# Two 128-token tiles of the shared expert's down product in one PSUM bank, and the last batch's transposes at another place in the queues

## Chip, cores and metric

One core of a Trainium2 chip runs the whole program: two transformer layers in one launch. The metric is device time in microseconds (us), from start to end of one execution.

## What is computed

The input is 4 batches of 512 tokens with 256 channels. Layer 0 is windowed attention and an int8 feed-forward block, layer 1 is causal attention and a mixture of experts, with a residual sum and a layer norm behind each of the four. The change lies in the mixture of experts:

```python
scores = sigmoid(x @ gate_w.T)                 # 16 experts
topv, topi = top_k(scores, 2)                  # two experts a token
y = (silu(x @ sw1.T) * (x @ sw3.T)) @ sw2.T    # shared expert, 352 inner columns
y += sum of weight * mlp(x, expert) over the two chosen experts
out = layernorm(x + y)
```

## The kernel before

Five engine programs, each an instruction queue written out by hand, run side by side and meet at semaphores. An engine takes its queue strictly in order, so a wait holds everything queued behind it on that engine. fp32 factors are split into a high part (copied by ACT) and a low part (subtracted by DVE), and a product is a sum over both parts.

Between the last attention step (it ends near 612 us) and the loop over expert tiles (from 695 us) lies the *shared stage*. All engines take part in it, and it holds three pieces of work:

- **The shared expert.** The 2048 tokens are 16 tiles of 128, four to a batch j. First a batch's tiles are turned: two PE transposes a tile (`turn_in`, L2383, called by `sh_input(j, t)` and, for the last batch, by `x3_input(t)`, which first waits for that tile's layer norm), ACT's high part (`turned_hi`, L1393), DVE's low part (`turned_lo`, L1749). Such a job takes PSUM bank 2 or 7 in turn, and waits until the low part of the job two before it is done. The jobs run in the order batch 0, 1, 3, 2. Then comes the up product of chunk c = 3j + m: the 352 inner columns are chunks of 128, 128 and 96, and `sh_upward(c)` (L2397) is 8 matmuls of 512 columns. It waits for `sh_h` >= c - 1, that is for DVE's multiply of chunk c - 2. Chunk c then passes ACT's SiLU (`shared_silu`, L1400), DVE's multiply (`shared_h`, L1758), ACT's high part (`shared_hi`, L1407) and DVE's low part (`shared_lo`, L1767). The results lie in a ring of 5 chunks, and so `shared_hi(c)` waits from chunk 5 on for the down products of the batch whose chunk it overwrites (`sh_down`, L1412). The down product of tile t (`sh_downward`, L2413) is 6 matmuls of 256 columns into half of bank 2 (even t) or 7 (odd t). It waits for all three low parts of its batch, and for the sum of tile t - 2. `shared_y(t)` (L1773) on DVE adds it to x.
- **Routing.** PE's `router` (L2029) and `count_of`, and DVE's `score_of`, `largest`, `largest_at`, `one_hot`, `choose` and `slots` (L1593 to L1633) give each token its two slots, batch by batch. POOL scatters the tokens into the slots (`scatter`, L866) and works out the layer norms' roots (`rstd_of`, L840); ACT applies the norm (`norm(2, t)`, L1211).
- **Placement.** DVE's `place_tiles`, `place_rows` and `place_ends` (L1778 to L1809) work out which expert owns which tile of slots. SP's loads of the slot tiles wait for the integer row numbers that `place_ends` writes (`owned`, L684).

The loop over 47 expert tiles (`run_steps`) starts on PE behind the last of the 16 sums (L2543) and is followed by the output norm.

```python
            pe.wait_ge(sh_y.sem, TT)
            run_steps(pe, tensor_step)
```

The orders around the change, before. PE (L2443 to L2475): up 2, the four tiles of batch 1, a count, up 3, the four tiles of batch 3, router, down 0 and 1, up 4, count, down 2 and 3, the four tiles of batch 2, up 5 to 8, down 4 to 7, up 9 to 11, down 8 to 15. On DVE (L1818 to L1881) and ACT (L1434 to L1463) the matching steps stand in like order; `place_ends` stands on DVE between the multiply and the low part of chunk 9.

Of the kernel before, what the change touches and what calls it, by code (L numbers as in the profile page):

```python
# [12 lines left out]
P = 128  # L13
# [140 lines left out]
def x3_job(t):  # L154
    return 2 * NT + t
# [119 lines left out]
def build(nc, x, wqkv0, wo0, sink, w_gate, w_up, w_down, s_gate, s_up, s_down,  # L275
# [27 lines left out]
    with ctx:  # L303
# [760 lines left out]
        def _(act):  # L1064
# [342 lines left out]
            def shared_hi(c):  # L1407
                n = CHUNKS[c % NC][1]
                act.wait_ge(sh_h.sem, c + 1)
                if c >= H_RING:  # L1410

                    act.wait_ge(sh_down.sem, NT * ((c - H_RING) // NC + 1))  # L1412
                act.activation(s_hT[0:n, c % H_RING, 0, :], s_h[0:n, c % 2, :], ACT.Copy).then_inc(sh_hhi.sem, 1)
# [22 lines left out]
            shared_hi(0)  # L1436
            norm(2, TT - NT)
            norm(2, TT - NT + 1)
            shared_hi(1)
            shared_in_hi(1, 0)  # L1440
            shared_in_hi(1, 1)
# [4 lines left out]
            shared_silu(2)  # L1446
            shared_hi(2)
            for t in range(NT):
                turned_hi(x3_job(t), xT[:, 0, :, t * P:(t + 1) * P])
# [13 lines left out]
            act.wait_ge(sh_down.sem, TT)  # L1463
# [42 lines left out]
        def _(dve):  # L1506
# [266 lines left out]
            def shared_y(t):  # L1773
                dve.wait_ge(sh_down.sem, t + 1)
                dve.tensor_tensor(out=y_all[:, t, :], in0=ps[:, (2, 7)[t % 2], 0:C], in1=x_all[:, t, 0:C],
                                  op=ALU.add).then_inc(sh_y.sem, 1)
# [48 lines left out]
            one_hot(B - 2)  # L1825
            norm(2, TT - NT + 2, 6)
            norm(2, TT - NT + 3, 6)
            choose(B - 2)
            shared_lo(0)
            shared_in_lo(1, 0)  # L1830
            shared_in_lo(1, 1)
            shared_lo(1)
            shared_in_lo(1, 2)
            shared_in_lo(1, 3)
            slots(B - 2, 5, 0)
            shared_h(2)
# [11 lines left out]
            shared_y(1)  # L1848
            slots(B - 1, 6, NT * E)
            dve.tensor_copy(count[:], ps[:, 6, 2 * NT * E:2 * NT * E + E]).then_inc(counts_in.sem, 1)  # L1850
            shared_y(2)
            shared_y(3)
# [15 lines left out]
            for t in range(NT, 2 * NT):  # L1868
                shared_y(t)
            shared_lo(8)  # L1870
            shared_h(9)
            place_ends()
# [4 lines left out]
            for t in range(2 * NT, 3 * NT):  # L1877
                shared_y(t)
            shared_lo(11)
            for t in range(3 * NT, TT):  # L1880
                shared_y(t)  # L1881
# [50 lines left out]
        def _(pe):  # L1932
# [480 lines left out]
            def sh_downward(t):  # L2413
                j = t // NT
                pe.wait_ge(sh_hlo.sem, (j + 1) * NC)
                if t == 0:
                    pe.wait_ge(xg_lo.sem, x3_job(NT - 1) + 1)
                if t == NT:
                    pe.wait_ge(xg_lo.sem, TT)
                if t >= 2:  # L2420
                    pe.wait_ge(sh_y.sem, t - 1)
                for m, (c0, n) in enumerate(CHUNKS):
                    for part in (0, 1):
                        ins = pe.matmul(ps[:, (2, 7)[t % 2], 0:C], s_hT[0:n, (j * NC + m) % H_RING, part, t % NT * P:(t % NT + 1) * P],
                                        sw2_sb[0:n, m, :], start=(m + part == 0), stop=(m == NC - 1 and part == 1))
                ins.then_inc(sh_down.sem, 1)
# [20 lines left out]
            count_of(B - 2, 5, 0, False)  # L2447
            sh_upward(3)
            for t in range(NT):
                x3_input(t)  # L2450
# [4 lines left out]
            sh_downward(1)  # L2455
            sh_upward(4)
            count_of(B - 1, 6, NT * E, True)
            sh_downward(2)
            sh_downward(3)
            pe.wait_ge(sh_y.sem, NT)  # L2460
# [6 lines left out]
            for t in range(NT, 2 * NT):  # L2467
                sh_downward(t)
# [3 lines left out]
            for t in range(2 * NT, 3 * NT):  # L2472
                sh_downward(t)
            for t in range(3 * NT, TT):
                sh_downward(t)  # L2475
# [67 lines left out]
            pe.wait_ge(sh_y.sem, TT)  # L2543
# [58 lines left out]
```

## Time and profile before

| | |
|---|---|
| median of 3 runs | 820.29 us (817.08 to 820.93) |
| the profiled execution | 820.18 us |
| its span in the profile | 818.1 us |
| shared stage, end of attention to first expert tile | about 612 to 695 us |
| expert tiles | about 695 to 780 us |
| mean granted TensorE clock | 0.93 |

The times of trace rows are us from the start of the span; 2.1 us of the execution lie around it. PE is the matmul engine, PEld its weight loads, DVE the vector engine, ACT the scalar engine, POOL GpSimd, SP the engine that issues most transfers. PEclk is the granted clock as a share of 2.4 GHz: 0.50 is the lower of its two levels. Rows carry lines of the kernel: `L2424` is the down product, `L2409` the up product, `L2387` a transpose, `L2033` the router, `L1764` the multiply, `L1413` and `L1770` a chunk's high and low part, `L1775` the sum, `L1802` the start of `place_ends`. A timeline row merges instructions of one line that follow each other; its duration runs from the first one's start to the last one's end. The ends of matmuls are modelled.

### The profile page before, as it was taken

What the parts mean: (1) busy time and instruction counts of PE and PEld (TensorE: products, weight loads), DVE (VectorE), ACT (ScalarE), POOL (GpSimd) and SP (SyncE); (2) the same over time, 40 slices, a digit from 0 to 9 for tenths busy, and PEclk for the clock granted to TensorE, in tenths of its full rate; (3) what the DMA queues carried; (4) which work ended last, traced back from release to release, by engine and by line L of the source; (5) the groups of instructions that cost most, each with busy time, mean ns of one, the idle gap of its engine ahead of it and who ended that gap; (6) DMA issues with size and microseconds to landing.
All of it is one profiled execution on the core that took longest, in us unless ns stands there. A gap on an engine that the chain in (4) does not pass through costs nothing.

```text
span 818.1 us, 13820 instructions
## 1 busy us (share of the span) xinstructions
PE 682.1 (83%) x4513; PEld 510.5 (62%) x4513; DVE 514.6 (63%) x1202; ACT 443.3 (54%) x929; POOL 491.7 (60%) x734
## 2 busy tenths in 40 slices
PE   6178889698888997787998988997986777999967
PEld 3166556465467886665665655664655656889956
DVE  2666676576465445376666756685746575899925
ACT  3346765565663653626777656554654432666514
POOL 5948787777757776955538457466467640355520
PEclk9599999899999998899999989998999697999989
DMA  5695483553270001263636635785455410344463
GB/s 169 195 281 135 122 196 90 138 141 77 78 124 8 1 1 64 90 118 113 176 87 174 170 72 142 183 184 149 126 177 150 121 52 27 104 150 157 143 225 116
DMA packets 55885, 102.82 MB, mean 126 GB/s; under 512 B 9796, under 2 KB 23880, under 8 KB 54696
## 3 DMA queue, kind: packets, MB, share of 16 engines
q1 hardware_dynamic: 42928, 73.09, 35.1%
q0 software_dynamic: 8416, 23.30, 10.0%
q10 hardware_dynamic: 4472, 5.54, 2.1%
q8 instruction: 38, 0.62, 0.4%
q14 instruction: 31, 0.25, 0.1%
HBM read 49.60 MB, written 45.01 MB: 116 GB/s over the span
## 4 chain that ended last, share of the span: by engine, by line
PE 49%; POOL 18%; DVE 12%; issue 10%; ACT 7%; DMA 4%; ACTq 1%; SPq 0%; POOLq 0%; DVEq 0%
PE ps L2121 5%; PE ps L2078 5%; PE ps L2518 5%; PE ps L2104 4%; PE ps L1953 4%; POOL prob L862 3%; PE ps L1974 3%; POOL fT L912 3%; PE ps L2535 3%; DVE negmax L1545 3%; PE ps L2245 3%; POOL rstd L846 2%; DVE den L1553 2%; PE ps L2228 2%; PE ps L2100 2%
## 5 line engine op out<-in xcount | busy, mean ns | idle before, releaser
L1545 DVE TENSOR_REDUCE negmax<-ps 128x2 fp32r<-128x512 f32 (+4 forms) x304 | 186.5, 625 | 116.7 <-PE ps L2078 113.4
L2078 PE MATMUL ps<-kT,qT 127*128 127x192 f32 (+5 forms) x512 | 159.7, 381 | 0.0
L1201 ACT ACTIVATE prob<-ps 128x512 f32<-128x512 f32 (+1 forms) x192 | 94.6, 524 | 68.9 <-PE ps L2104 67.6
L862 POOL TENSOR_SCALAR_AFFINE_SELECT prob<-prob 128x512 f32<-128x512 f32 (+1 forms) x192 | 112.7, 614 | 0.0
L2078 PEld LDWEIGHTS ps<-kT,qT 127*128 127x128 f32 (+1 forms) x512 | 98.5, 206 | 2.7
L1054 POOL DMA_INDIRECT token_y<-ys_sb,y_row x47 | 45.0, 958 | 71.7 <-DVE ys_sb L1908 71.1
L1197 ACT ACTIVATE prob<-ps 128x384 f32<-128x384 f32 (+1 forms) x128 | 65.2, 548 | 40.1 <-PE ps L2100 39.2
L2121 PE MATMUL ps<-prob,v_aug 128*32 128x256 f32 (+4 forms) x1024 | 79.7, 420 | 5.1 <-POOL prob L862 3.5
L2104 PE MATMUL ps<-qT,kT 128*128 128x512 f32 (+3 forms) x256 | 76.1, 355 | 7.0 <-ACT prob L1201 6.8
L857 POOL TENSOR_TENSOR carry_p<-neg_half 128x1 f32<-128x1 f32 x80 | 16.3, 204 | 92.1 <-ACT prob L1201 73.9
L2071 PE MATMUL ps<-band,ident_b 128*128 128x384 bf16 (+1 forms) x128 | 48.5, 379 | 25.8 <-DMA kT<-stack_k 19.0
L2104 PEld LDWEIGHTS ps<-qT,kT 128*128 128x128 f32 x256 | 47.9, 200 | 33.1 <-ACT prob L1201 21.4
L2100 PE MATMUL ps<-qT,kT 128*128 128x384 f32 (+1 forms) x128 | 52.9, 420 | 14.9 <-ACT prob L1197 10.3
L1553 DVE RECIPROCAL den<-den 128x128 f32<-128x128 f32 x64 | 58.8, 932 | 5.2 <-DMA den<-turned_o 5.2
L1214 ACT ACTIVATE x_all<-x_all,shift,rstd 128x256 f32<-128x256 f32 x48 | 28.1, 599 | 58.3 <-POOL shift L849 58.3
L2074 PE MATMUL ps<-causal_q,ident_b 128*128 128x128 bf16 (+2 forms) x176 | 45.8, 260 | 14.4 <-DVE negmax L1545 14.0
L814 POOL TENSOR_TENSOR rope_sb<-raw_sb,rot 128x512 f32<-128x512 f32 x28 | 36.0, 1284 | 35.3 <-ACT raw_sb L1126 17.4
L1531 DVE TENSOR_TENSOR rope_sb<-rope_sb,swap_sb 128x512 f32<-128x512 f32 x28 | 30.5, 1089 | 38.5 <-POOL swap_sb L816 38.5
L1677 DVE SCALAR_TENSOR_TENSOR fuse_sb<-ps,su_sb,gate_sb 128x512 f32<-128x512 f32 x32 | 23.9, 745 | 42.3 <-ACT gate_sb L1293 19.4
L912 POOL TENSOR_TENSOR fT<-fuse_sb,fT 128x512 fp32r<-128x512 f32 x32 | 41.6, 1304 | 14.2 <-ACT fT L1301 14.2
L1974 PE MATMUL ps<-xh,wqkv_s 128*128 128x512 f32 x168 | 45.9, 412 | 3.5 <-DVE xh L1524 3.5
L2228 PE MATMUL ps<-xF,wu_sb 128*128 128x512 f32 x128 | 37.5, 418 | 10.7 <-DVE fuse_sb L1677 10.7
(241 smaller groups left out, 1608.3 us busy)
## 6 DMA issues: line engine op xcount, KB each, us to landing
stack_q<-hi_sb SPq DMA_DIRECT2D x16, 512.0 KB, 2.9
turned_o<-oT SPq DMA_DIRECT2D x32, 256.0 KB, 2.1
stack_k<-hi_sb SPq DMA_DIRECT2D x12, 512.0 KB, 3.6
qT<-stack_q SPq DMA_DIRECT2D x16, 384.0 KB, 4.7
qT<-stack_q SPq DMA_DIRECT2D x32, 192.0 KB, 4.6
kT<-stack_k SPq DMA_DIRECT2D x32, 192.0 KB, 5.0
xs_sb<-slot_x SPq DMA_DIRECT2D x47, 129.0 KB, 2.1
w_sb<-in_w POOLq DMA_DIRECT2D x16, 352.0 KB, 3.4
```

Source lines behind the costliest of these rows:

```text
L862: ins = pool.affine_select(out=sel, in_=sel, compare_op=ALU.is_ge, fill=0.0, base=base, pattern=[[0, GH], [sign, hi_q - lo_q]], channel_mu ...
L912: pool.tensor_tensor(out=fT[:, 1, m, :], in0=fuse_sb[:, n % 2, :], in1=fT[:, 0, m, :].bitcast(F32), op=ALU.subtract).then_inc(f_lo.sem, 1)
L1197: act.activation(prob0[:, part % PROB_BUFS, heads, off:off + q], ps[:, bank, 0:2 * q].rearrange("p (h q) -> p h q", h=2), ACT.Exp, scale=S ...
L1201: act.activation(prob1[:, part % PROB_BUFS, i % GH, 0:cols], ps[:, bank, 0:cols], ACT.Exp, scale=SCALE).then_inc(exped[1].sem, 1)
L1545: dve.tensor_reduce(out=negmax[:, g % 2, t, j * m:(j + 1) * m], in_=ps[:, k % 2, 0:m * n].rearrange("p (h n) -> p h n", n=n), axis=AX.X, o ...
L1553: dve.reciprocal(den[l][:, c % 2, at], den[l][:, c % 2, at]).then_inc(inverted[l].sem, 1)
L1974: ins = pe.matmul(ps[:, bank, :], wqkv_s[l][:, w_part, k, c0:c0 + P], xh[:, a, k, :], start=(i + k == 0), stop=(i == 2 and k == KC - 1))
L2078: ins = pe.matmul(dst[:, jj, :], qT[l][r][0:RAW_ROWS[l], k if l == 0 else k % 2, t * P:(t + 1) * P], kT0[r][0:RAW_ROWS[0], k0:k0 + n] if l ...
L2100: ins = pe.matmul(ps[:, bank, 0:2 * n].rearrange("p (h n) -> p h n", h=2), kT0[r][:, kt * P:(kt + 1) * P], qT0[r][:, h % 2 * 2:h % 2 * 2 + ...
L2104: ins = pe.matmul(ps[:, bank, col:col + n], kT1[r][:, key_at(h), kt * P:(kt + 1) * P], qT1[r][:, h // 2, q0:q0 + n], start=True, stop=True ...
L2121: ins = pe.matmul(ps[32 * j:32 * j + 32, 4, q0:q0 + n], v_aug[l][:, v_tile(b * NT + kt), head, :], prob[l][:, part % PROB_BUFS, j, off:off ...
L2228: ins = pe.matmul(ps[:, bank + n % 2, :], w[:, k, m * P:(m + 1) * P], xF[b % 2][:, part, k, :], start=(part + k == 0), stop=(part == 1 and ...
```

## The change

- The down product is made for a pair of tiles (2 pair and 2 pair + 1): 12 matmuls, the two tiles side by side in one bank, bank 2 for even pairs and 7 for odd. There is one semaphore step a pair, and one DVE sum of 512 columns in place of two of 256.
- A pair waits for the sum of the pair two before it, where a tile waited for the tile two before it.
- On PE the last batch's tiles 0 and 1 are turned ahead of up 3, tiles 2 and 3 stay behind it. On ACT the high parts of batch 1's tiles 0 and 1 move ahead of the last batch's norms, and those of the last batch's tiles 0 and 1 ahead of chunk 2's.
- On DVE the low parts of batch 1's tiles 0 and 1 move up between the norms' sums, `one_hot` of batch 2 moves behind those, `shared_lo(1)` behind batch 1's low parts, and `slots` of batch 2 behind the multiply of chunk 2. `place_ends` moves from behind the multiply of chunk 9 to ahead of it.

```diff
@@ -1409,7 +1409,7 @@
-                    act.wait_ge(sh_down.sem, NT * ((c - H_RING) // NC + 1))
+                    act.wait_ge(sh_down.sem, NT // 2 * ((c - H_RING) // NC + 1))
                 act.activation(s_hT[0:n, c % H_RING, 0, :], s_h[0:n, c % 2, :], ACT.Copy).then_inc(sh_hhi.sem, 1)
@@ -1434,19 +1434,21 @@
             shared_hi(0)
+            shared_in_hi(1, 0)
+            shared_in_hi(1, 1)
             norm(2, TT - NT)
...
             shared_hi(1)
-            shared_in_hi(1, 0)
-            shared_in_hi(1, 1)
             norm(2, TT - NT + 2)
...
             shared_silu(2)
+            turned_hi(x3_job(0), xT[:, 0, :, 0:P])
+            turned_hi(x3_job(1), xT[:, 0, :, P:2 * P])
             shared_hi(2)
-            for t in range(NT):
-                turned_hi(x3_job(t), xT[:, 0, :, t * P:(t + 1) * P])
+            turned_hi(x3_job(2), xT[:, 0, :, 2 * P:3 * P])
+            turned_hi(x3_job(3), xT[:, 0, :, 3 * P:4 * P])
             shared_silu(3)
@@ -1460,7 +1462,7 @@
             act.wait_ge(*slotted.at(B - 1, 1))
-            act.wait_ge(sh_down.sem, TT)
+            act.wait_ge(sh_down.sem, TT // 2)
@@ -1770,10 +1772,11 @@
-            def shared_y(t):
-                dve.wait_ge(sh_down.sem, t + 1)
-                dve.tensor_tensor(out=y_all[:, t, :], in0=ps[:, (2, 7)[t % 2], 0:C], in1=x_all[:, t, 0:C],
-                                  op=ALU.add).then_inc(sh_y.sem, 1)
+            def shared_y(pair):
+                at = slice(2 * pair, 2 * pair + 2)
+                dve.wait_ge(sh_down.sem, pair + 1)
+                dve.tensor_tensor(out=y_all[:, at, :], in0=ps[:, (2, 7)[pair % 2], :].rearrange("p (t c) -> p t c", c=C),
+                                  in1=x_all[:, at, 0:C], op=ALU.add).then_inc(sh_y.sem, 1)
@@ -1822,18 +1825,18 @@
             norm(2, TT - NT + 1, 5)
-            one_hot(B - 2)
+            shared_in_lo(1, 0)
+            shared_in_lo(1, 1)
             norm(2, TT - NT + 2, 6)
             norm(2, TT - NT + 3, 6)
+            one_hot(B - 2)
             choose(B - 2)
             shared_lo(0)
-            shared_in_lo(1, 0)
-            shared_in_lo(1, 1)
-            shared_lo(1)
             shared_in_lo(1, 2)
             shared_in_lo(1, 3)
+            shared_lo(1)
+            shared_h(2)
             slots(B - 2, 5, 0)
-            shared_h(2)
             for t in range(NT):
@@ -1845,11 +1848,9 @@
             shared_y(0)
-            shared_y(1)
             slots(B - 1, 6, NT * E)
             dve.tensor_copy(count[:], ps[:, 6, 2 * NT * E:2 * NT * E + E]).then_inc(counts_in.sem, 1)
-            shared_y(2)
-            shared_y(3)
+            shared_y(1)
             shared_lo(3)
@@ -1865,20 +1866,20 @@
             shared_h(8)
-            for t in range(NT, 2 * NT):
-                shared_y(t)
+            shared_y(2)
+            shared_y(3)
             shared_lo(8)
+            place_ends()
             shared_h(9)
-            place_ends()
             shared_lo(9)
...
             shared_h(11)
-            for t in range(2 * NT, 3 * NT):
-                shared_y(t)
+            shared_y(4)
+            shared_y(5)
             shared_lo(11)
-            for t in range(3 * NT, TT):
-                shared_y(t)
+            shared_y(6)
+            shared_y(7)
@@ -2410,19 +2411,21 @@
-            def sh_downward(t):
-                j = t // NT
+            def sh_downward(pair):
+                j = 2 * pair // NT
                 pe.wait_ge(sh_hlo.sem, (j + 1) * NC)
-                if t == 0:
+                if pair == 0:
                     pe.wait_ge(xg_lo.sem, x3_job(NT - 1) + 1)
-                if t == NT:
+                if pair == NT // 2:
                     pe.wait_ge(xg_lo.sem, TT)
-                if t >= 2:
-                    pe.wait_ge(sh_y.sem, t - 1)
-                for m, (c0, n) in enumerate(CHUNKS):
-                    for part in (0, 1):
-                        ins = pe.matmul(ps[:, (2, 7)[t % 2], 0:C], s_hT[0:n, (j * NC + m) % H_RING, part, t % NT * P:(t % NT + 1) * P],
-                                        sw2_sb[0:n, m, :], start=(m + part == 0), stop=(m == NC - 1 and part == 1))
+                if pair >= 2:
+                    pe.wait_ge(sh_y.sem, pair - 1)
+                for side in (0, 1):
+                    at = slice((2 * pair + side) % NT * P, ((2 * pair + side) % NT + 1) * P)
+                    for m, (c0, n) in enumerate(CHUNKS):
+                        for part in (0, 1):
+                            ins = pe.matmul(ps[:, (2, 7)[pair % 2], side * C:(side + 1) * C], s_hT[0:n, (j * NC + m) % H_RING, part, at],
+                                            sw2_sb[0:n, m, :], start=(m + part == 0), stop=(m == NC - 1 and part == 1))
                 ins.then_inc(sh_down.sem, 1)
@@ -2445,34 +2448,32 @@
             count_of(B - 2, 5, 0, False)
+            x3_input(0)
+            x3_input(1)
             sh_upward(3)
-            for t in range(NT):
-                x3_input(t)
+            x3_input(2)
+            x3_input(3)
             pe.wait_ge(xg_lo.sem, x3_job(NT - 1) + 1)
...
             sh_downward(0)
-            sh_downward(1)
             sh_upward(4)
             count_of(B - 1, 6, NT * E, True)
-            sh_downward(2)
-            sh_downward(3)
-            pe.wait_ge(sh_y.sem, NT)
+            sh_downward(1)
+            pe.wait_ge(sh_y.sem, NT // 2)
             for t in range(NT):
...
             sh_upward(8)
-            for t in range(NT, 2 * NT):
-                sh_downward(t)
+            sh_downward(2)
+            sh_downward(3)
             sh_upward(9)
...
             sh_upward(11)
-            for t in range(2 * NT, 3 * NT):
-                sh_downward(t)
-            for t in range(3 * NT, TT):
-                sh_downward(t)
+            for pair in range(4, TT // 2):
+                sh_downward(pair)
@@ -2540,7 +2541,7 @@
             pe.wait_ge(w2_in.sem, 16 * E // 4)
-            pe.wait_ge(sh_y.sem, TT)
+            pe.wait_ge(sh_y.sem, TT // 2)
             run_steps(pe, tensor_step)
```

## Rows read from the trace of the kernel before

**Rows 1.** The page, busy time, share of span, instructions of each engine

```profile
PE 682.1 (83%) x4513; PEld 510.5 (62%) x4513; DVE 514.6 (63%) x1202; ACT 443.3 (54%) x929; POOL 491.7 (60%) x734
```

**Rows 2.** Chain that ended last, 612 to 696 us: start us, us, what

```profile
686.00 1.99 PE ps L2424 x12
...
688.07 0.64 ACT s_hT L1413
...
689.48 5.13 PE ps L2424 x24
...
694.63 0.43 DVE y_all L1775
...
695.31 0.42 PE ps L2509 x2
```

**Rows 3.** Timeline of PE from 667 us: start, us, what [idle before <-releaser]

```profile
667.02 2.10 PE L2409 MATMUL ps<-xgT,sw_sb 128*96 128x512 f32 x8 [2.08 <-DVE s_h L1764]
668.96 1.60 PE L2424 MATMUL ps<-sw_sb,s_hT 128*128 128x256 f32 x12
672.76 2.29 PE L2424 MATMUL ps<-sw_sb,s_hT 128*128 128x256 f32 x12 [2.21 <-DVE y_all L1775]
674.86 6.67 PE L2409 MATMUL ps<-xT,sw_sb 128*128 128x512 f32 x24
```

**Rows 4.** Timeline of DVE from 671 us, columns as in rows 3

```profile
671.61 0.68 DVE L1764 TENSOR_TENSOR s_h<-ps,s_act 96x512 f32<-96x512 f32 x1
672.21 0.74 DVE L1775 TENSOR_TENSOR y_all<-ps,x_all 128x256 f32<-128x256 f32 x2
...
678.49 0.69 DVE L1764 TENSOR_TENSOR s_h<-ps,s_act 128x512 f32<-128x512 f32 x1 [1.99 <-ACT s_act L1405]
679.10 0.93 DVE L1802 TENSOR_TENSOR past_rows<-past,jump 128x752 f32<-128x752 f32 x1
...
682.25 0.69 DVE L1770 TENSOR_TENSOR s_hT<-s_h,s_hT 128x512 fp32r<-128x512 f32 x1
...
684.85 0.68 DVE L1764 TENSOR_TENSOR s_h<-ps,s_act 96x512 f32<-96x512 f32 x1
```

**Rows 5.** Timeline of ACT from 675 us, columns as in rows 3

```profile
675.15 0.63 ACT L1413 ACTIVATE s_hT<-s_h 96x512 fp32r<-96x512 f32 x1 [5.05 <-PE ps L2424]
```

**Rows 6.** Windows: stretch, its us, PE, PEld, DVE, ACT, POOL busy, PEclk, DMA, GB/s

```profile
632.00:634.00 2.00, 0.00 (x0) 0.00 (x0) 1.85 (x10) 1.27 (x3) 1.62 (x4) 1.00 1.13 250
...
638.00:640.00 2.00, 1.75 (x4) 1.47 (x5) 1.71 (x6) 0.31 (x2) 1.60 (x2) 0.50 0.60 196
...
668.00:670.00 2.00, 2.00 (x14) 1.72 (x13) 1.97 (x5) 1.13 (x3) 0.00 (x0) 1.00 0.05 19
...
674.00:676.00 2.00, 2.00 (x8) 1.81 (x8) 0.84 (x3) 0.63 (x1) 0.00 (x0) 0.50 0.00 0
```

**Rows 7.** Timeline of SP, its queue, from 682 us, columns as in rows 3

```profile
682.73 16.61 SPq L681 DMA_DIRECT2D xs_sb<-slot_x  x6
```

**Rows 8.** Timeline of PE from 635 to 658 us, columns as in rows 3

```profile
635.58 1.00 PE L2387 MATMUL ps<-ident,x_all 128*128 128x128 f32 x4 [4.16 <-DVE xgT L1751]
...
638.25 3.78 PE L2409 MATMUL ps<-xgT,sw_sb 128*128 128x512 f32 x8 [1.42 <-DVE xgT L1751]
...
645.26 4.46 PE L2033 MATMUL ps<-gw_s,xT 128*128 128x16 f32 x24 [0.93 <-DVE xT L1751]
...
652.27 2.38 PE L2409 MATMUL ps<-xgT,sw_sb 128*128 128x512 f32 x8
...
657.08 0.66 PE L2387 MATMUL ps<-ident,x_all 128*128 128x128 f32 x4 [0.52 <-DVE y_all L1775]
```

**Rows 9.** Timeline of ACT from 636 us, columns as in rows 3

```profile
636.54 0.60 ACT L1214 ACTIVATE x_all<-x_all,shift,rstd 128x256 f32<-128x256 f32 x1 [1.35 <-POOL shift L849]
```

**Rows 10.** Timeline of DVE from 637 to 651 us, columns as in rows 3

```profile
637.44 0.76 DVE L1751 TENSOR_TENSOR xgT<-ps,xgT 128x256 fp32r<-128x256 f32 x2 [0.99 <-ACT xgT L1395]
...
650.07 0.37 DVE L1596 TENSOR_SCALAR score<-score 128x64 f32<-128x64 f32 x1 [3.67 <-ACT score L1390]
```

## Prediction

> **What bounds the kernel now.** I began with the page: PE is busy for 83% of the span [rows 1], but that is a mean over stages, and the change touches only the shared stage. The chain of waits for that stage comes next. Its last links [rows 2] are down products (L2424), the high part of chunk 11 (L1413), down products again, a sum on DVE (L1775), and then the first transposes of the expert loop at 695.31. So the loop starts when this chain ends, and a us taken from the chain is a us off the kernel, if nothing else holds the loop back. SP does not: it issues the first load of slot tiles at 682.73 [rows 7], 12.6 us ahead of the loop.
>
> PE's timeline shows the knot in the chain. Down 4 and 5 run from 668.96 to 670.56; down 6 starts only at 672.76, after 2.21 us of waiting for DVE's sum of tile 4 [rows 3]. That sum starts at 672.21, right behind the multiply of chunk 8 [rows 4]: DVE was busy with placement. ACT's high part of chunk 8 then waits until 675.15 for down 7 [rows 5], though its input was ready at 671.61 + 0.68 = 672.29. And up 9 starts at 674.86 instead of 670.6. On top of that PE, having idled, gets the lower clock: 1.00 in 668 to 670, 0.50 in 674 to 676 [rows 6].
>
> **The tail, with pairs.** I lay out the new queues from up 8 on, in the times of before, and shift them afterwards by what the front gives. Up 8 starts at 667.02 and hands over at 668.96, so an up product at the full clock costs 1.94 [rows 3]. Twelve matmuls of a down product cost 1.60 there; 24 in a row I take as 3.1.
>
> - PE: pairs 2 and 3 go into two free banks, so pair 3 no longer waits for a sum: 668.96 to 672.1. Up 9 to 674.0 (it needs the multiply of chunk 7, long done), up 10 to 676.0 (chunk 8's multiply is done at 672.29). Up 11 needs chunk 9's multiply.
> - DVE: behind chunk 8's multiply come two sums of 512 columns. The trace of before has no such sum. The nearest rows are the multiply, which also reads 512 fp32 columns from PSUM and as many from SBUF, 0.68, and two sums of 256 back to back, 0.74 [rows 4]. I take 0.69, with 0.6 and 0.8 as bounds; over eight pairs that is worth 1.1 us at most either way, and less on the path. So: sums to 673.6, low part of chunk 8 to 674.2 (its high part waits now for pair 3 at 672.1, and so only for its own input at 672.3, and is done at 673.0).
> - `place_ends` costs 682.25 - 679.10 = 3.15 [rows 4] and is now ahead of chunk 9's multiply: 674.2 to 677.35. It used to run while ACT worked on chunks 9 and 10; now it runs while PE does up 9 and 10. What is queued behind it pays: chunk 9's multiply, ready for it at about 674.7, ends at 678.0, and up 11 on PE waits for that (676.0 to 678.0 idle).
> - Then the chain alternates, 0.64 for a high part and 0.69 for a low part or a multiply [rows 2, 4]: high 9 to 678.65, low 9 679.3, multiply 10 680.0, high 10 680.65, low 10 681.3, multiply 11 682.0. Before, that last one ended at 684.85 + 0.68 = 685.53. ACT's SiLUs of chunks 10 and 11 fall into the gaps.
> - PE: up 11 to 680.0, pairs 4 and 5 to 683.1. Here high part 11 waits for pair 5, as it waited before for down 11 until 688.07 [rows 2]: to 683.75. DVE does the sum of pair 5 meanwhile, low part 11 is done at 684.5.
> - Pairs 6 and 7 to 687.6, the last sum to 688.3, and 0.24 later (the step from 695.07 to 695.31 in [rows 2]) the loop's first transposes at 688.5.
>
> Against 695.31 the tail gives 6.8 us. Of these 2.0 come from the last 24 matmuls, 5.13 us at the lower clock before [rows 2] and 3.1 now; I expect the full clock there: PE's longest idle stretch from 667 on is 2.0 us, with 7 us of unbroken work ahead of it, where before it waited 2.21 us after 1.6 us of down products [rows 3] and 1.5 us again right ahead of the last ones (687.99 to 689.48 [rows 2]). No transfer is moved; the loads of slot tiles are issued some 5 us sooner, along with `place_ends`, and all scatters have been issued by then.
>
> The Trainium skill (VectorE: DVE Perf Modes, section "The TRN2 errata") speaks of a fixed cost for each instruction, 120 cycles at 0.96 GHz beside one cycle a column where the source is PSUM; by its figures I estimate 0.66 for a sum of 512 columns and 0.78 for two of 256. By the page the eight pairs would thus save 1.0 us of DVE, by the rows 0.4, because the second small sum starts before the first has ended.
>
> **The front.** Before, the four tiles of batch 1 stand still for long: PE has nothing from 631.4 until 635.58 [rows 6, 8], as ACT's high parts of tiles 0 and 1 are queued behind two norms. The new order lets those two through at once. But tiles 2 and 3 of batch 1 still stand behind the norm of tile 15, at 636.54 on ACT [rows 9], which POOL's roots decide; DVE's sums for it come up to 0.4 later now, because two low parts (0.76 [rows 10]) go ahead of them and only `one_hot` out of the way. So up 3 does not start sooner: its last low parts are again those of 637.44 [rows 10], and two turned tiles go ahead of it (four transposes, 0.66 at 657.08 [rows 8], partly beside the low parts). I take 0.4 later than 638.25; 0 and 0.8 are the bounds.
>
> Behind up 3, PE needed 645.26 - (638.25 + 3.78) = 3.23 us for two rounds of turning [rows 8]; now one round is left, half of that, 1.6. The router thus starts 1.6 - 0.4 = 1.2 sooner. The scores follow it on DVE (at 650.07 before [rows 10]), and so do pair 0, up 4 (652.27), the count, pair 1. The pair's sum comes only when both its tiles are done, 0.69 behind them, and batch 2's tiles at 657.08 wait for it as before for the sum of tile 3 [rows 8]. Of the 1.2 I keep 0.8: part of it falls into work at the lower clock [rows 6], where work done sooner is done slower. Bounds: 0, if all of it is lost so, and 2.2, if the router (4.46 us) stays at the full clock for the time by which it starts sooner. From there to chunk 8's multiply the chain is DVE's queue, which the change leaves alone, and passes 0.8 on.
>
> **Sum.** 6.8 + 0.8 = 7.6 us off the profiled execution's 820.18: 812.6. That execution lies 0.1 under the median of the runs, 820.29, so I predict 812.7.
>
> **Rivals.**
> - *The clock falls again in the tail.* PE has gaps at 676.0 and 683.1, 2.0 and 1.4 us; a gap of that size stands ahead of the fall at 674 [rows 3, 6]. The last pairs then cost 5.13 again, which gives 814.7; pairs 4 and 5 too, 816.7. For it: the gaps. Against it: the unbroken work ahead of the first of them. Chance 0.22. The Trainium skill (TensorE: Matmul & The Clock Gate, section "HAM oscillation") also says that gaps of idle put the clock back and sustained work raises it; the trace agrees, with 0.50 after the 2.21 us.
> - *The front loses.* Up 3 is the head of the whole stage; if DVE's later norm sums cost 0.8 there and the round saved on PE only becomes waiting for the routing, the front gives 0 and the time is 813.5. Chance 0.08.
> - *The gain stays in the stage.* If the loop is held by something other than the last sum (slot loads, expert weights), or if `place_ends` ahead of chunk 9 costs the tail what the pairs give, the time stays near 819. For it: three engines wait behind `place_ends`. Against it: it hides behind up 9 and 10 but for 2.0 us, and SP's row. Chance 0.08.
> - *Slower: the lower clock through the whole tail.* If PE is at 0.50 from up 8 to the last pair, an up product costs 3.8 (8 matmuls in 3.78 at 638.25 [rows 8]) and two pairs 5.13: up 8 to 670.8, pairs to 676.0, up 9 and 10 to 683.5, up 11 to 687.3, pairs to 692.4, high and low part 11 to 693.8, pairs to 698.9, loop at 699.9. That is 4.6 later than before, 824.9. It decides from the point where the first two up products and the pairs between them all fall at the lower level. Against it: PE is fuller than before in just this stretch, and the clock was 1.00 in 668 to 670 [rows 6]. Chance 0.05.
>
> The forecast itself has the remaining 0.57.
>
> **How the numbers follow.** The forecast's own range is 811 to 814.5, from the bounds of the front and of the sums. The rival of the clock reaches to 816.7. So 810.3 to 816.9 leaves out the two last rivals and a little at the lower end: 0.16. A difference of 0.5%, 4.1 us, is about what a measurement of this kernel can tell from none. Faster than 816.2: forecast, losing front and most of the clock's case, 0.83. Within 0.5%: the rest of the clock's case and the gain that stays, 0.12. Slower: 0.05.
>
> **What the next profile would show.** Right: no wait of L2424 for the sum between pairs 2 and 3; high part 8 on ACT within 1 us of its multiply; up 9 at about 671; the loop's first transposes near 687.7; L1775 eight times at about 0.69. The front is right if the router starts near 644 and up 3 not before 638.2. Wrong: the clock at 0.50 in the last pairs, more than 2.5 us of PE idling ahead of up 11, or a first transpose of the loop that waits for a load instead of for the sum.

## The result, and the profile after

| | before | after |
|---|---|---|
| median of 20 runs of each | 818.68 us (815.89 to 825.02) | 811.83 us (808.77 to 818.33) |
| the profiled execution, its span | 820.18, 818.1 us | 809.51, 807.4 us |
| mean granted clock in it | 0.93 | 0.93 |

The ratio of the times is 0.9933, with an interval of 0.9913 to 0.9952: by the ratio the change takes 5.5 us (3.9 to 7.1) off 818.7, while the two medians lie 6.85 us apart. Faster was forecast, 7.6 us of it, and 812.7. The time came out closer than the gain, because the kernel before, at 820.29 over 3 runs, lies at 818.68 over 20; that part is luck.

The page's first line shows eight DVE instructions fewer than in [rows 1], 1194 for 1202: eight sums of 512 columns for sixteen of 256.

```profile
PE 679.6 (84%) x4513; PEld 507.6 (63%) x4513; DVE 513.2 (64%) x1194; ACT 443.7 (55%) x929; POOL 492.3 (61%) x734
```

PE's timeline of the changed kernel follows (columns as in [rows 3]; the up product is now L2410, the down product L2427, a transpose L2388, the router L2034, the multiply L1766, the sum L1778).

```profile
604.65 1.51 PE L1954 MATMUL ps<-gw_s,xo 128*128 128x16 f32 x12
613.26 3.75 PE L2410 MATMUL ps<-xgT,sw_sb 128*128 128x512 f32 x8 [0.49 <-DVE xgT L1753]
...
619.88 3.76 PE L2410 MATMUL ps<-xgT,sw_sb 128*128 128x512 f32 x8
627.60 2.01 PE L2410 MATMUL ps<-xgT,sw_sb 128*96 128x512 f32 x8
...
637.31 3.76 PE L2410 MATMUL ps<-xgT,sw_sb 128*128 128x512 f32 x8
...
642.86 2.85 PE L2034 MATMUL ps<-gw_s,xT 128*128 128x16 f32 x24 [0.93 <-DVE xT L1753]
...
653.30 0.66 PE L2388 MATMUL ps<-ident,x_all 128*128 128x128 f32 x4 [0.78 <-DVE y_all L1778]
...
663.17 2.09 PE L2410 MATMUL ps<-xgT,sw_sb 128*96 128x512 f32 x8 [2.00 <-DVE s_h L1766]
665.10 3.03 PE L2427 MATMUL ps<-sw_sb,s_hT 128*128 128x256 f32 x24
667.97 3.87 PE L2410 MATMUL ps<-xT,sw_sb 128*128 128x512 f32 x16
674.04 2.09 PE L2410 MATMUL ps<-xT,sw_sb 128*96 128x512 f32 x8 [2.20 <-DVE s_h L1766]
675.97 3.02 PE L2427 MATMUL ps<-sw_sb,s_hT 128*128 128x256 f32 x24
680.50 3.14 PE L2427 MATMUL ps<-sw_sb,s_hT 128*128 128x256 f32 x24 [1.50 <-DVE s_hT L1772]
684.62 0.63 PE L2510 MATMUL ps<-ident,xs_sb 128*128 128x128 f32 x4 [0.99 <-DVE y_all L1778]
```

Where [rows 3] had 2.21 us of waiting for a sum between down 5 and 6, pairs 2 and 3 are 24 matmuls in a row from 665.10, and up 9 follows at 667.97, 4.80 us after up 8's start (7.84 before). A new wait stands ahead of up 11: 2.20 us for chunk 9's multiply. The last 24 down products take 3.14 us (5.13 in [rows 2]). From up 8 to the loop it is 21.45 us, where it was 28.29.

The chain of waits of the same kernel (start us, us, what) tells what sets this stretch now: DVE, from the multiply of chunk 8 through two sums, a low part, the eight steps of `place_ends` and the multiply of chunk 9.

```profile
667.83 0.60 DVE s_h L1766
668.43 1.20 DVE y_all L1778 x2
669.63 0.60 DVE s_hT L1772
670.23 0.86 DVE past_rows L1805
...
673.00 0.27 DVE repeat_to L1812
673.29 0.70 DVE s_h L1766
674.04 2.09 PE ps L2410 x8
```

DVE's timeline shows the same work with whole durations, two large sums 1.28 us, one 0.69, and 3.14 us from the start of `place_ends` to the multiply behind it:

```profile
668.35 1.28 DVE L1778 TENSOR_TENSOR y_all<-ps,x_all 128x512 f32<-128x512 f32 x2
...
670.15 0.93 DVE L1805 TENSOR_TENSOR past_rows<-past,jump 128x752 f32<-128x752 f32 x1
...
673.29 0.69 DVE L1766 TENSOR_TENSOR s_h<-ps,s_act 128x512 f32<-128x512 f32 x1
...
683.67 0.69 DVE L1778 TENSOR_TENSOR y_all<-ps,x_all 128x512 f32<-128x512 f32 x1 [0.74 <-PE ps L2427]
```

ACT's high part of chunk 8, which [rows 5] had waiting for a down product, now waits only for its own multiply and starts 0.04 us after it (668.43), as its row in ACT's timeline shows:

```profile
668.47 0.64 ACT L1413 ACTIVATE s_hT<-s_h 96x512 fp32r<-96x512 f32 x1 [2.21 <-DVE s_h L1766]
```

The windows of this profile (columns as in [rows 6]) have the clock at 1.00 through the tail:

```profile
668.00:672.00 4.00, 3.84 (x18) 2.80 (x16) 3.97 (x7) 1.23 (x2) 0.00 (x0) 1.00 0.00 0
...
680.00:684.00 4.00, 3.14 (x24) 2.93 (x24) 1.46 (x3) 0.27 (x1) 0.00 (x0) 1.00 0.00 0
```

The two profiled executions differ by 10.7 us, more than the code does. 3.73 of them lie ahead of the change: the gate's first 12 matmuls on the attention output (L1954, L1953 before) come at 604.65 here and at 608.38 before, behind unchanged code. I therefore measure all kernels from this row: the *first half*, from it to the first transposes of batch 2 (653.30 here), and the *second half*, from there to the loop's first transposes (684.62). (Where an expectation speaks of the front, it is from up 2 to batch 2's transposes, and the tail is from up 8 to the loop.) Here is PE's timeline of the kernel before at the start of the first half, up 0 behind the gate's row:

```profile
608.38 1.51 PE L1953 MATMUL ps<-gw_s,xo 128*128 128x16 f32 x12
616.77 2.10 PE L2409 MATMUL ps<-xgT,sw_sb 128*128 128x512 f32 x8 [0.94 <-DVE xgT L1751]
```

| kernel | first half | second half | sum | median us (runs) | ratio to before |
|---|---|---|---|---|---|
| before, first profile | 48.70 | 38.23 | 86.93 | 818.68 (20) | |
| before, second | 48.66 | 36.61 | 85.27 | 817.65 (1) | |
| changed, first | 48.65 | 31.32 | 79.97 | 811.83 (20) | 0.9933 (0.9913 to 0.9952) |
| changed, second | 48.68 | 33.99 | 82.67 | 816.36 (1) | |
| pairs alone | 48.94 | 33.93 | 82.87 | 817.60 (12) | 0.9991 (0.9957 to 1.0025) |
| moves alone | 48.48 | 36.88 | 85.36 | 816.81 (12) | 0.9982 (0.9950 to 1.0013) |
| waits of before on pairs | 46.44 | 37.12 | 83.56 | 817.85 (12) | 0.9997 (0.9974 to 1.0020) |
| placement back | 47.73 | 33.46 | 81.19 | 813.78 (12) | 0.9925 (0.9895 to 0.9954) |
| front back | 48.93 | 34.12 | 83.05 | 814.40 (12) | 0.9941 (0.9912 to 0.9970) |
| fillers on PE | 46.22 | 31.37 | 77.59 | 809.44 (6) | 0.9892 (0.9853 to 0.9931) |
| tiles first | 47.71 | 32.21 | 79.92 | 810.86 (11) | 0.9919 (0.9894 to 0.9944) |
| placement split | 46.28 | 29.03 | 75.31 | 810.64 (8) | 0.9919 (0.9882 to 0.9957) |
| tiles first, placement split | 45.87 | 32.00 | 77.87 | 811.06 (6) | 0.9869 (0.9830 to 0.9909) |
| the same, count later | 44.95 | 31.65 | 76.60 | 811.52 (6) | 0.9873 (0.9836 to 0.9910) |

Ratios are to runs of the kernel before in the same batch (medians 818.4 to 821.2). They use fast runs alone, which leaves out one of pairs alone, 825.16 us. Each profile is of one execution: of the fastest run of pairs alone, of the waits of before on pairs and of the placement split, of the slowest of tiles first and of both together. The sums of the stage are not medians.

### The profile page after: what moved, and what is told of

It is laid out like the page before. It is cut to its first block, busy times and chain, and to the rows that moved or that the text cites. A ratio compares the mean times of both kernels' runs of the same rounds, so it can differ in the third digit from the quotient of the medians.

```text
span 807.4 us, 13803 instructions
## 1 busy us (share of the span) xinstructions
PE 679.6 (84%) x4513; PEld 507.6 (63%) x4513; DVE 513.2 (64%) x1194; ACT 443.7 (55%) x929; POOL 492.3 (61%) x734
## 4 chain that ended last, share of the span: by engine, by line
PE 50%; POOL 17%; DVE 12%; issue 9%; ACT 7%; DMA 5%; ACTq 1%; SPq 0%; POOLq 0%; DVEq 0%
PE ps L2122 5%; PE ps L2079 5%; PE ps L2519 5%; PE ps L1954 5%; PE ps L2105 4%; POOL prob L862 3%; PE ps L1975 3%; POOL fT L912 3%; DVE negmax L1547 3%; PE ps L2536 3%; DVE den L1555 3%; PE ps L2246 3%; PE ps L2101 2%; POOL rstd L846 2%; PE ps L2410 2%
## 5 line engine op out<-in xcount | busy, mean ns | idle before, releaser
L2072 PE MATMUL ps<-band,ident_b 128*128 128x384 bf16 (+1 forms) x128 | 48.4, 378 | 25.6 <-DMA kT<-stack_k 18.8
L2229 PE MATMUL ps<-xF,wu_sb 128*128 128x512 f32 x128 | 37.5, 417 | 10.7 <-DVE fuse_sb L1679 10.7
```

The source lines that it names most:

```text
L2072: pe.matmul(dst, ident_b[:], band[:, m0:m0 + n].unsqueeze(1).to_broadcast([P, mh, n]), start=True, stop=False, skip_group_check=True)
```

## The experiments

The theory: the gain comes from the pairs, because a pair finds a free bank and PE no longer waits for a sum; the moves in the front give about 1 us; the placement's move is neutral. The rivals: the moves make the gain, or each part makes its own share.

Three diffs serve the first kernels. (a) puts the front's order back, here PE's part (ACT's and DVE's likewise); (b) puts the placement back; (c) puts the waits of before on the pairs.

(a)

```diff
-            x3_input(0)
-            x3_input(1)
             sh_upward(3)
-            x3_input(2)
-            x3_input(3)
+            for t in range(NT):
+                x3_input(t)
```

(b)

```diff
-            place_ends()
             shared_h(9)
+            place_ends()
             shared_lo(9)
```

(c)

```diff
-                if pair >= 2:
-                    pe.wait_ge(sh_y.sem, pair - 1)
+                if pair >= 1:
+                    pe.wait_ge(sh_y.sem, pair)
```

**Pairs alone**: the changed kernel with (a) and (b).

> Pairs alone, all queue orders as before. Two stretches are read from each profile: the front, from up 2's first matmul to batch 2's first transposes (28.1 us before, 25.7 after), and the tail, from up 8's first matmul to the loop's first transposes (28.3 before, 21.5 after). Theory A (the tail's gain is the waits that pairs remove: pair 3 for a sum, high part 8 for the down products; the place of the row placement is neutral; the front is a gain of its own): tail 21.5 +- 1, front 28.1 +- 1, time 812 (6.8 us under before). Rival B (the tail's gain needs the placement ahead of chunk 9): tail 24 or more, time 815 or more. Rival C (most of the gain is the front): time 816 or more. Every stretch can carry up to 2 us more or less where the granted clock changes level elsewhere.

**Moves alone**: the kernel before with (a) and (b) reversed.

> The moves alone (transposes, low parts, placement ahead of chunk 9), down products and sums tile by tile as before. Theory A: front 25.7 to 27.3 (the router at the full or at the lower clock), tail 26 to 28.3 as the waits for sums stay, time 814.3 to 817. Rival B: tail 25 or less. Rival C: time 813 or less.

**Waits of before on pairs**: the changed kernel with (c), so that each pair waits for the sum of the pair right before it. That is somewhat stricter than before, where down 6 waited for the sum of tile 4 alone.

> The changed kernel, but a pair waits for the sum of the pair just before it, as if there were one bank. This brings back the wait for a sum without bringing back the small sums. Front and tail as for the earlier runs (changed kernel: 25.7 and 21.5). Theory A (PE's wait for the sums is what the tail of before lost): pair 3 starts 2.6 later, chunk 8's high part and all behind it some 2, and pairs 5 and 7 wait again: tail 24.5 to 26, time 815 to 817. Rival D (DVE's queue with the placement in it sets the tail, and the wait for sums hides beside it): tail 22.5 or less, time 812 to 813.5.

With (c) the whole gain is gone, 0.9997, and so is the short second half: 37.12 us. PE's timeline of that kernel has the waits for sums between the pairs of a batch back, 2.50, 1.17 and 0.88 us:

```profile
670.27 1.67 PE L2427 MATMUL ps<-sw_sb,s_hT 128*128 128x256 f32 x12 [2.50 <-DVE y_all L1778]
...
687.61 1.67 PE L2427 MATMUL ps<-sw_sb,s_hT 128*128 128x256 f32 x12 [0.88 <-DVE y_all L1778]
```

Its time, 817.85, lies a little above the 815 to 817 expected. The moves alone give 0.9982, no difference that can be told, with a second half of 36.88. So the free bank is needed, and half as many sums do not make the gain: the kernel with (c) has the large sums too. The four profiles without a free bank have second halves of 36.6 to 38.2, the ten with one 29.0 to 34.1.

But pairs alone missed the 812 that I expected: 0.9991 over 12 runs. Its profile is of its fastest run (812.4) and has the short second half, 33.93. The record has the mean granted clock of each run: 0.935 to 0.939 in its four fastest (812.4 to 815.0), 0.917 to 0.930 in the other eight (816.7 to 825.2). Where in the kernel their clock was lower stands in no trace. So over the runs the free bank without either move shows no gain, and with one of them (the next two kernels) it does: that the gain needs a move beside the free bank is a rival which these runs do not refute, and this stays open. In the profile the cost of leaving the placement where it was is plain. PE's row of the last 24 down products has a wait of 2.99 us for chunk 11's low part ahead of it, and they run at the lower clock:

```profile
681.02 5.49 PE L2425 MATMUL ps<-sw_sb,s_hT 128*128 128x256 f32 x24 [2.99 <-DVE s_hT L1770]
```

**Placement back**: the changed kernel with (b) alone.

> The changed kernel with the row placement put back between multiply and low part of chunk 9. Theory A: front 25.7, tail 21.5 +- 0.7 (it hides equally well in both places), time as the changed kernel, 811.8 +- 1. Rival B: tail 24 or more, time 814 or more.

**Front back**: the changed kernel with (a) alone.

> The changed kernel with the transposes, low parts and routing of the front in the old order. Theory A: front 28.1, tail 21.5, time 812.6 to 814.2 (the front is worth 0.8 to 2.4). Rival C: time 816 or more. If the front is worth nothing: time 811.8.

Each of them keeps the gain, 0.9925 and 0.9941, and neither can be told from the changed kernel. From up 8 to the loop, though, they took 23.54 and 22.99 us, where 21.5 was expected of both. With the placement back, PE again waits 3.00 us there and loses the clock:

```profile
680.72 4.53 PE L2427 MATMUL ps<-sw_sb,s_hT 128*128 128x256 f32 x24 [3.00 <-DVE s_hT L1772]
```

So moving `place_ends` splits one wait of 3 us into two, 2.20 ahead of up 11 and 1.50 ahead of the last pairs, 0.7 us more in all, and the last pairs then keep the higher clock (1.4 us against this row): they take 3.14 us in all five profiles that have the free bank and `place_ends` whole ahead of chunk 9's multiply, and 5.49 and 4.53 in the two with the placement back. No interval resolves what is left of that in the time.

**Fillers on PE**: nothing is left out; 18 matmuls of 512 bf16 columns, of which nothing is read, keep PE busy in its two idle stretches ahead of up 3 (2.43 and 2.29 us in the changed kernel); up 3 had the lower clock there.

```diff
             pe.wait_ge(*summed[2].ge(last + 2))
+            for _ in range(9):
+                pe.matmul(ps[:, 5, :].rearrange("p (a n) -> p a n", a=NT), ident_b[:],
+                          ident_b[:].unsqueeze(1).to_broadcast([P, NT, P]), start=True, stop=True)
             count_of(B - 2, 5, 0, False)
+            pe.wait_ge(*summed[2].ge(TT))
+            for _ in range(9):
+                pe.matmul(ps[:, 6, :].rearrange("p (a n) -> p a n", a=NT), ident_b[:],
+                          ident_b[:].unsqueeze(1).to_broadcast([P, NT, P]), start=True, stop=True)
```

> The changed kernel with 18 filling matmuls of 512 bf16 columns, 9 ahead of and 9 behind the count of batch 2, in banks that are free there, where PE idles twice for 2.3 us ahead of up 3. Theory E (the idling ahead of up 3 puts the front at the lower clock, and that is most of what is left there): up 3 takes 2.1 in place of 3.8, down pair 0 1.6 in place of 2.8, front 22.5 to 23.5, time 809 to 810.5. Rival: the fillers delay the count and the transposes, or the clock falls all the same: front 25 or more, time 812 or more.

The first part came as asked: up 3 ran at the full clock, 2.10 us. But the router then fell to the lower one, 4.27 for 2.85, as PE's timeline shows, and from up 2 to batch 2's transposes it was 25.60, as without fillers (25.70), where 22.5 to 23.5 was expected. The time, 809.44, does lie in the range expected, but not by the way that was argued for: the first half of this profile, 46.22, is shorter nearly all ahead of up 2, where no filler stands. Whether the fillers gain anything stays open, as the interval of the ratio overlaps that of the changed kernel.

```profile
637.65 2.10 PE L2410 MATMUL ps<-xgT,sw_sb 128*128 128x512 f32 x8
...
641.69 4.27 PE L2034 MATMUL ps<-gw_s,xT 128*128 128x16 f32 x24 [0.93 <-DVE xT L1753]
```

**Tiles first**: batch 1's tiles 2 and 3 ahead of the last two norms, on ACT and (not shown) on DVE.

```diff
             shared_hi(1)
-            norm(2, TT - NT + 2)
-            norm(2, TT - NT + 3)
             shared_in_hi(1, 2)
             shared_in_hi(1, 3)
+            norm(2, TT - NT + 2)
+            norm(2, TT - NT + 3)
```

> The changed kernel with the high parts of batch 1's tiles 2 and 3 ahead of the norms of tiles 14 and 15 on ACT, and their low parts right behind those norms' sums on DVE. The prediction said that up 3 stays where it was because these tiles wait behind the norm of tile 15. Theory A: up 3 starts 6.2 to 6.7 after up 2 in place of 9.7, the router 10.5 to 12 in place of 15.3, front 21 to 23, time 807 to 809.5. Rival: the routing of batch 2 that is now later on DVE, or POOL's scatters, take the place: front 24.5 or more, time 811 or more.

Up 3 came 7.57 us after up 2 (9.71 in the changed kernel), later than expected. From up 2 to batch 2's transposes it took 24.76 (25.70): one us only. Batch 2's count, queued on PE ahead of up 3, now waited 3.09 us for DVE's `choose` (2.43 in the changed kernel):

```profile
640.64 0.19 PE L2044 MATMUL ps<-chosen,tri 128*128 128x64 bf16 x1 [3.09 <-DVE chosen L1619]
```

**Placement split**: `place_ends` in three pieces, behind the multiplies of chunks 9, 10 and 11, each a length that fits into a wait for ACT; chunk 11's low part goes ahead of the sum of pair 5.

```diff
-            place_ends()
             shared_h(9)
+            place_ends(0)
             shared_lo(9)
             shared_h(10)
+            place_ends(1)
             shared_lo(10)
             shared_h(11)
+            place_ends(2)
             shared_y(4)
-            shared_y(5)
             shared_lo(11)
+            shared_y(5)
```

> The changed kernel with the row placement in three pieces, behind the multiplies of chunks 9, 10 and 11, where DVE would wait for ACT, and the low part of chunk 11 ahead of the sum of pair 5. Theory A: up 11 follows up 10 without a gap, the last pairs start 2 sooner, tail 19 to 20, time 809.5 to 810.5. Rival F: the gap only moves to the front of the last pairs, where the clock then falls (as with the placement put back): tail 21.5 or more, time 812 or more.

The wait ahead of up 11 is gone in PE's timeline: up 9 to 11 are 24 matmuls in a row. From up 8 to the loop it took 19.10 us for 21.45, as expected; the time, 0.9919, can't be told from the changed kernel's.

```profile
669.55 5.71 PE L2415 MATMUL ps<-xT,sw_sb 128*128 128x512 f32 x24
675.10 3.03 PE L2432 MATMUL ps<-sw_sb,s_hT 128*128 128x256 f32 x24
679.72 3.14 PE L2432 MATMUL ps<-sw_sb,s_hT 128*128 128x256 f32 x24 [1.59 <-DVE s_hT L1772]
```

**Both, and both with the count later**: the last two together; then batch 2's count behind the last batch's transposes as well (and its slots on DVE likewise).

```diff
-            pe.wait_ge(*summed[2].ge(last + 2))
-            count_of(B - 2, 5, 0, False)
             x3_input(0)
...
             x3_input(3)
+            pe.wait_ge(*summed[2].ge(last + 2))
+            count_of(B - 2, 5, 0, False)
```

> The third chunk's tiles 2 and 3 turned ahead of batch 3's last two norms (as in the run with tiles first) and the placement in three pieces (as in the run with it split), together. If the two ends of the stage are independent: from up 2 to batch 2's first transposes 24.6 to 25.6 us (24.76 and 25.69 in those runs, 25.70 in the changed kernel), from up 8 to the loop 19 to 20 (19.10, against 21.45), the whole 53.5 to 55.5 against 57.0, and the time 1.5 to 3.5 us under the changed kernel's 811.8, so 808.3 to 810.3. Rival: the end of the stage runs at the higher clock only where the front left it rested or busy in a certain way, so that a front moved again brings the lower clock back into the last pairs: tail 21 to 23, whole 56 to 58, time 811 to 813.

> The kernel with both, and batch 2's count on TensorE queued behind the last batch's transposes and not ahead of them, with its slots on VectorE behind the last batch's low parts. If the count, which waited for VectorE's choose, was what held up 3 in the run with tiles first (up 3 at 7.57 us after up 2, the count's wait 3.09 ahead of it): up 3 at 5.9 to 6.5, the router at 10.5 to 12 (12.73 there), from up 2 to batch 2's transposes 22.5 to 24, tail 19 to 20, the time 806.5 to 809. Rival: ScalarE's norms and high parts set it, in their queue, and the count only waited beside them: up 3 at 7.2 to 7.7, router 12.4 to 13, front 24.5 to 25.5, and the time that of the kernel with both. A third outcome, the clock: the router comes sooner but at the lower clock (4.3 to 4.5 us against 2.85), and the front gives 1 us less than the first case says.

The times stand at 811.1 and 811.5, no lower than with either part alone. (The ratios, 0.9869 and 0.9873, are to a kernel before that ran at 821.2 in this batch. By them the two would beat the changed kernel by 0.6%, with intervals just apart; the medians don't show it, and the changed kernel did not run in this batch, so this stays open.) From up 8 to the loop the two took 22.16 and 21.76 us, not 19 to 20, as the rival with the clock had it; that the moved front is what brought the lower clock back is not shown by one profile of each. With both, it was 26.52 us from up 2 to batch 2's transposes, not 24.6 to 25.6, and the last 24 down products fell to the lower clock, 4.63 us, behind a wait of 1.60, the same wait but for 0.01 behind which they took 3.14 in the kernel with the placement split:

```profile
683.26 4.63 PE L2432 MATMUL ps<-sw_sb,s_hT 128*128 128x256 f32 x24 [1.60 <-DVE s_hT L1772]
```

The count was not what held up 3, either. With it out of the way up 3 came 8.04 us after up 2 and not at 5.9 to 6.5: PE's transposes of the last batch wait for low parts of batch 1 instead, 2.59 us, and behind them up 3 takes 3.76, at the lower clock. That is later than the rival's 7.2 to 7.7, too.

```profile
635.71 1.09 PE L2393 MATMUL ps<-ident,x_all 128*128 128x128 f32 x4 [2.59 <-DVE xgT L1753]
```

**The same code again**: both kernels unchanged, for a second profile.

> The kernel before once more, for a second profile of the same code. If the lengths of the stage belong to the code: from up 2 to batch 2's first transposes 27.5 to 28.5 us (28.11 in the first profile), from up 8 to the loop's first transposes 27.5 to 29 (28.29), with the lower clock again in the last 24 down products (5.0 to 5.5). Rival, that a single profile's clock sets them: either one comes out more than 1.5 us from the first profile.

> The changed kernel once more. If the lengths of the stage belong to the code: front 25.4 to 26 us (25.70), the router at the higher clock (2.8 to 3.2), tail 21.2 to 23 (21.45), with the last 24 down products at 3.0 to 3.2. Rival, that a single profile's clock sets them: router 4.2 to 4.6 and front 26.8 to 27.5, or the last down products above 4.2 and the tail 22.5 to 24.

From up 8 on, the kernel before took 26.74 us (28.29 first) and the changed one 22.97 (21.45); from up 2 to batch 2's transposes 29.33 (28.11) and 25.70 (25.70). The tail of the kernel before is 1.55 us off its first profile, as the rival had it, that of the changed one 1.52. (One more run of the kernel before in this batch, without a profile, took 822.82 us.) Second profile of the changed kernel, PE's timeline:

```profile
608.98 1.50 PE L1954 MATMUL ps<-gw_s,xo 128*128 128x16 f32 x12
617.57 3.75 PE L2410 MATMUL ps<-xgT,sw_sb 128*128 128x512 f32 x8 [0.49 <-DVE xgT L1753]
...
659.71 7.39 PE L2410 MATMUL ps<-xgT,sw_sb 128*96 128x512 f32 x24
668.68 2.07 PE L2410 MATMUL ps<-xgT,sw_sb 128*96 128x512 f32 x8 [1.58 <-DVE s_h L1766]
670.59 3.04 PE L2427 MATMUL ps<-sw_sb,s_hT 128*128 128x256 f32 x24
...
679.54 2.71 PE L2410 MATMUL ps<-xT,sw_sb 128*96 128x512 f32 x8 [2.21 <-DVE s_h L1766]
682.05 3.98 PE L2427 MATMUL ps<-sw_sb,s_hT 128*128 128x256 f32 x24
687.53 3.14 PE L2427 MATMUL ps<-sw_sb,s_hT 128*128 128x256 f32 x24 [1.50 <-DVE s_hT L1772]
```

The waits are the same as in the first, 2.21 and 1.50. The clock is not: up 11 takes 2.71 for 2.09 and the pairs behind it 3.98 for 3.02, 1.5 us. In the kernel before the clock moved too (PE's timeline of its second profile): its wait between down 5 and 6 was 0.69, as the lower clock stretched the work ahead of it; 3.04 stood between down 9 and 10.

```profile
669.79 2.15 PE L2424 MATMUL ps<-sw_sb,s_hT 128*128 128x256 f32 x12
672.62 1.67 PE L2424 MATMUL ps<-sw_sb,s_hT 128*128 128x256 f32 x12 [0.69 <-DVE y_all L1775]
...
684.32 2.58 PE L2424 MATMUL ps<-sw_sb,s_hT 128*128 128x256 f32 x12 [3.04 <-DVE y_all L1775]
688.39 4.50 PE L2424 MATMUL ps<-sw_sb,s_hT 128*128 128x256 f32 x24 [1.50 <-DVE s_hT L1770]
```

## Why the prediction was right, and where it was not

- **The knot and its end: right, but not the whole.** The wait for the sum was the knot, and the free bank undoes it; put back, it takes the whole gain with it. That the free bank is enough is not shown: pairs alone gave 0.9991. In the changed kernel's first profile the steps behind up 8 lie close to those laid out: up 9 at 4.80 (5.1 laid out), up 11 at 10.87 (11.0), pairs 4 and 5 at 12.80 (13.0), the last pairs at 17.33 (17.5), the loop at 21.45 (21.5). The prediction names the wait of 2.21 alone; the profile before has a longer one for a sum, 3.05 us between down 9 and 10, which the layout removes unnamed by setting pairs 4 and 5 in a row. PE's timeline of the kernel before:

```profile
686.00 1.97 PE L2424 MATMUL ps<-sw_sb,s_hT 128*128 128x256 f32 x12 [3.05 <-DVE y_all L1775]
```

- **The placement: its price was right.** It takes 3.14 us on DVE (3.15), and up 11 waits 2.20 for it (2.0). That it would not cost the pairs' gain was right as well.
- **The large sum: right**, 0.69 and not one of the bounds; two in a row 1.28. The Trainium skill (VectorE: DVE Perf Modes, section "The TRN2 errata") also states (N + 151)/0.96 ns for an fp32 sum of two tensors, 691 for N = 512, where the section's PSUM row made it 0.66. The trace agrees with the first.
- **The tail's 6.8: mis-sized, by the clock.** The first profiles differ by 6.84 from up 8 on, the second ones by 3.77: means 27.52 and 22.21, so 5.3. That the first pair hit 6.8 is thus luck in part. "I expect the full clock there" held for the last 24 matmuls in both profiles of the changed kernel. The layout has up 11 and pairs 4 and 5 at the full clock as well, and that failed in the second: the rival whose clock falls again, in part.
- **The front's 0.8: not shown.** The router did move up: 15.26 us after up 2 (16.29 before), with 1.79 us of turning behind up 3 for 3.23. But up 0 and up 1 had run at the lower clock just ahead, 3.75 and 3.76 us, and from the gate's row the first half takes 48.65 and 48.68 in the changed kernel, 48.70 and 48.66 before. Six profiles with the moved front reach from 46.3 to 48.7, four with the old one from 48.7 to 48.9: 1.1 in the mean, with a spread of 2.4. From that row the router even starts later than before, 38.21 us behind it against 36.88. The time was lost ahead of up 2 (22.95 us from the gate's row, 20.59 before), in code that the change leaves alone, and not as the term's lower bound, 0, had it, in work done sooner and slower. Behind a like start the moved front does look shorter: where up 2 came 20.5 to 20.6 us after the gate's row, the first half was 48.70, 48.94 and 48.93 with the old front and 47.73 and 46.28 with the moved one; where it came after 19.33, 48.66 and 46.44. These are too few for a size, and whether the edit has to do with the slow start stays open.
- **The sum.** 7.6 was predicted; the stage is 4.8 shorter in the mean of two profiles each (86.10 and 81.32), the runs 5.5 by their ratio. The step that failed takes the granted clock of one profile for a property of the code.

## What to carry to other kernels

Where an engine waits for a buffer to be emptied, count the buffers before the work: filling a bank whole halves the hand-overs, and with two banks the two pairs of a batch need not wait for each other's sum. Here no kernel without that gained, the one with as few instructions and a wait between the pairs included; alone, over 12 runs, it gave no gain that can be told either (0.9991), and with one of the moves it did. Where a stretch alternates between two clock levels, take a second profile of the same code before a difference of 1 or 2 us is given to an edit, and start all measures at a row that the edit does not touch.

## What the hardware showed unexpectedly

- The same wait can be followed by either clock level. The last 24 down products took 3.14 us behind waits of 1.50 and 1.59, and 4.63 behind 1.60; in the two profiles of the kernel before they took 5.13 [rows 2] and 4.50 behind 1.50. Behind 2.99 and 3.00 they took 5.49 and 4.53. The Trainium skill (TensorE: Matmul & The Clock Gate, section "HAM oscillation") has idle gaps put the clock back; by these rows a gap alone does not tell whether it falls.
- Full clock in one stretch can go with the lower one in the next, and the other way round. With the moved front, up 0 and up 1 took 3.75 and 3.76 us and the router 2.85 in three profiles (both of the changed kernel and the one of the moves alone); with the waits of before on pairs, up 1 took 2.10 and the router 4.43. It is no rule: with the placement split it was 3.52 and 2.84 and then 2.85, with tiles first 3.75 and 3.76 and then 3.51. Nor was all of it given back: with the moved front the first half took 48.5 to 48.7 us where both ran at the lower clock, and 46.3 to 47.7 in the three profiles where one of them ran faster.
